# Storing expert outputs in slot order and gathering them per token in attention's turns

**Profile.** The page is one execution under the profiler, slowest core; times in us unless marked ns, Lnnn a source line. Parts: engine busy times, 40 slices in busy tenths (PEclk is TensorE's granted clock), DMA queues, the critical chain, the costliest instruction groups (busy, mean ns, idle before and its releaser), DMA issues.

```text
span 520.5 us, 11828 instructions
## 1 busy us (share of the span) xinstructions
PE 440.5 (85%) x3682; PEld 285.2 (55%) x3683; DVE 357.8 (69%) x1255; ACT 287.5 (55%) x571; POOL 222.0 (43%) x273
## 2 busy tenths in 40 slices
PE   7897999999995267888898898677989999999930
PEld 7652666766763145555555564454536666766610
DVE  4876567777777376887887875666825777677756
ACT  1773565665654256788787875561025665656520
POOL 8805367677644022135225112120054667776230
PEclk9688999999999578999999997996799999999995
DMA  7901011111100500000000000002011111112027
GB/s 220 331 6 42 20 47 45 50 43 48 44 27 32 161 2 2 1 3 2 3 0 0 1 1 3 0 2 82 0 42 31 52 40 46 47 48 43 24 65 202
DMA packets 24020, 24.17 MB, mean 46 GB/s; under 512 B 3817, under 2 KB 18801, under 8 KB 23986
## 3 DMA queue, kind: packets, MB, share of 16 engines
q1 hardware_dynamic: 18690, 12.95, 8.4%
q0 software_dynamic: 5296, 10.78, 7.5%
HBM read 15.43 MB, written 8.26 MB: 46 GB/s over the span
## 4 chain that ended last, share of the span: by engine, by line
PE 63%; DVE 15%; ACT 8%; DMA 5%; issue 4%; POOL 2%; SPq 1%; DVEq 0%; POOLq 0%; ACTq 0%
PE bank L558 15%; PE bank L576 12%; PE bank L567 6%; PE bank L557 5%; DVE mx L1234 4%; DMA yk<-y_scratch 2%; ACT early L910 2%; PE bank L526 2%; PE bank L1145 2%; PE bank L1020 2%; ACT wide L902 2%; PE bank L1081 2%; PE bank L1042 2%; PE bank L1063 2%; PE bank L549 2%
## 5 line engine op out<-in xcount | busy, mean ns | idle before, releaser
L304 POOL DMA_INDIRECT xg<-xn_scratch,slot_u x78 | 75.5, 967 | 80.3 <-DVE slot_u L721 45.3
L311 POOL DMA_INDIRECT y_scratch<-yo,dest_u x78 | 77.2, 990 | 64.8 <-ACT yo L432 50.8
L558 PE MATMUL bank<-w1s,xT 128*128 x156 | 87.8, 645 | 0.0
L576 PEld LDWEIGHTS bank<-w2c,hT 128*128 128x128 f32 x624 | 75.6, 192 | 21.5 <-issue 21.3
L576 PE MATMUL bank<-w2c,hT 128*128 x624 | 76.4, 275 | 2.2 <-ACT hT L439 1.5
L1234 DVE TENSOR_REDUCE mx<-bank 128x4 f32<-128x1024 f32 (+1 forms) x48 | 58.5, 1221 | 19.0 <-PE bank L1051 19.0
L757 DVE BATCH_NORM_STATS2 st<-wide 128x6 f32<-128x512 f32 x78 | 50.2, 685 | 30.9 <-ACT wide L417 30.2
L910 ACT ACTIVATE early<-bank 128x768 f32<-128x768 f32 x64 | 51.8, 812 | 23.6 <-PE bank L1071 23.1
L439 ACT COPY hT<-bank 128x1024 f32<-128x1024 f32 (+1 forms) x40 | 39.6, 991 | 36.1 <-PE bank L567 36.1
L417 ACT ACTIVATE wide<-bank 128x1024 f32<-128x1024 f32 (+1 forms) x40 | 39.9, 998 | 9.5 <-PE bank L558 7.7
L567 PE MATMUL bank<-ident,wide 128*128 128x128 f32 x312 | 41.2, 274 | 2.4 <-ACT wide L417 2.4
(11 more groups left out here) (273 smaller groups left out, 852.1 us busy)
## 6 DMA issues: line engine op xcount, KB each, us to landing
yk<-y_scratch SPq DMA_DIRECT2D x32, 128.0 KB, 2.3
w1s<-in_L_ffn_W_dram SPq DMA_DIRECT2D x1, 2048.0 KB, 15.5
xn_scratch<-xn SPq DMA_DIRECT2D x2, 1024.0 KB, 7.6
xg<-xn_scratch,slot_u POOLq DMA_INDIRECT x78, 2.5
y_scratch<-yo,dest_u POOLq DMA_INDIRECT x78, 2.3
out_dram<-xs SPq DMA_DIRECT2D x8, 128.0 KB, 2.0
g2b<-in_L_ffn_g_dram POOLq DMA_DIRECT2D x1, 512.0 KB, 5.9
early<-in_L_attn_Wq_dram SPq DMA_DIRECT2D x1, 64.0 KB, 9.4
```

The lines of the kernel that those rows point to most:

```text
L304: pool.indirect_dma_start(out=xg[:, u, :], out_offset=None, in_=xn_dram, in_offset=bass.IndirectOffsetOnAxis(ap=slot_u[:, n:n + 1], axis=0 ...
L311: pool.indirect_dma_start(out=y_dram, out_offset=bass.IndirectOffsetOnAxis(ap=dest_u[:, 2 * p + j:2 * p + j + 1], axis=0), in_=yo[:, p % 2 ...
L558: last = pe.matmul(bank[1 + 2 * u + j][:], xT[:, u, j, :], w1s[:, bass.ds(e * FF, FF)], start=False, stop=True)
L576: last = pe.matmul(bank[7][:, j * DIM:(j + 1) * DIM], hT[:, u, j, c * P:(c + 1) * P], w2c[:, bass.ds(e * (FC * DIM) + c * DIM, DIM)], star ...
```

**Timings so far.**

| | before |
|---|---|
| time, median of 3 runs | 529.06 us (526.17 to 530.53) |
| profiled execution, its own time | 522.27 us |
| its span in the profile | 520.5 us |
| PE busy | 440.5 us (85%) |
| DVE busy | 357.8 us (69%) |
| ACT busy | 287.5 us (55%) |
| POOL busy | 222.0 us (43%) |
| gathers `xg<-xn_scratch` (L304, GpSimd) | 78, 75.5 us busy, 2.5 us from issue to landing |
| scatters `y_scratch<-yo` (L311, GpSimd) | 78, 77.2 us busy, 2.3 us from issue to landing |
| plain loads `yk<-y_scratch` (L292, SyncE) | 32, 128 KB each, 2.3 us from issue to landing |

**Computes.**

```python
x = x + 0.5 * ffn(layernorm(x))       # expert stage f1
x = x + attn(layernorm(x))            # attention
x = x + 0.5 * ffn(layernorm(x))       # expert stage f2

def ffn(x):                           # E = 8 experts, K = 2 per token, F = 512
    p = softmax(x @ Wr + br)
    probs, idx = top_k(p, 2); probs = probs / probs.sum(-1)
    h = layernorm(relu(x @ W1[e] + b1[e])) * g1[e] + be1[e]
    y = layernorm(relu(h @ W2[e] + b2[e])) * g2[e] + be2[e]
    return sum over the token's two experts of probs * y
```

**Change tried.** In stage f1 the output tiles are stored by SyncE as they lie, in slot order, one plain transfer per pair; GpSimd issues only the gathers of the loop. SyncE's loads for stage f1 are gone. In attention GpSimd reads the rows of each token with indirect DMAs (four per batch: 2 tiles of tokens times 2 choices), by the token's slot number `posi`: batches 0 and 1 ahead of turn 0, batch t+2 at the end of turn t. The computation of `dest` is left out in f1. GpSimd's turns are unrolled in full. Stage f2 is as before.

```diff
-        posi = sb("posi", [P, TOPK * TT], I32)
+        posi = sb("posi", [P, TOPK * TT], U32)
...
         def moe_sync(...)
+            if first:
+                for p in range(PAIRS):
+                    k = min(2, SLOT_TILES - 2 * p)
+                    sp.wait_ge(S["yf"], p + 1)
+                    sp.dma_start(y_dram[2 * p * P:(2 * p + k) * P, :].rearrange("(j p) d -> p j d", p=P), yo[:, p % 2, 0:k, :]
+                                 ).then_inc(S[f"yst{p % 2}"], 16)
+                return
...
         def moe_gpsimd(...)
+            if first:
+                for p in range(PAIRS - 4):
+                    pool.wait_ge(S["xTp"], p + 3)
+                    for j in tiles[p + 4]:
+                        gather(2 * p + 8 + j, 2 * (p % 2) + j)
+                return
...
-                    act.wait_ge(S[f"yst{u}"], (m - u) * 16)
+                    act.wait_ge(S[f"yst{u}"], (m - u) * (8 if first else 16))
...
-            step(dve.scalar_tensor_tensor(dest_f[:], slot_f[:], 0.0, spare[:], ALU.is_equal, ALU.mult))
-            dve.tensor_tensor(dest_u[:], dest_f[:], slot_f[:], ALU.add).then_inc(S["dest"], 1)
+            if not first:
+                step(dve.scalar_tensor_tensor(dest_f[:], slot_f[:], 0.0, spare[:], ALU.is_equal, ALU.mult))
+                dve.tensor_tensor(dest_u[:], dest_f[:], slot_f[:], ALU.add).then_inc(S["dest"], 1)
...
         def att_gpsimd(pool, S):
+            def rows(b):
+                if b >= 2:
+                    pool.wait_ge(S[f"yld{b % 2}"], b // 2 * 64)
+                for t in (2 * b, 2 * b + 1):
+                    for k in range(TOPK):
+                        c = k * TT + t
+                        pool.indirect_dma_start(out=yk[:, k, t, :], out_offset=None, in_=y_dram[0:SLOT_TILES * P, :],
+                                                in_offset=bass.IndirectOffsetOnAxis(ap=posi[:, c:c + 1], axis=0)
+                                                ).then_inc(S[f"yld{b % 2}"], 16)
...
-            def turn(t, par):
+            pool.wait_ge(S["yst0"], 8 * PAIRS)
+            pool.wait_ge(S["yst1"], 8 * PAIRS)
+            rows(0)
+            rows(1)
+            for t in range(BATCH + 3):
                 A_, B_, C_, D_ = stages_of(t)
                 if A_:
                     pool.wait_ge(A["var"], t + 1)
                     pool.tensor_tensor(ars[:], ave[:], neg_half[:, 0:2], ALU.pow).then_inc(A["rs"], 1)
...
+                    combine(t + 1)
...
+                if t + 2 < BATCH:
+                    rows(t + 2)
...
-            turns(pool, turn)
...
         def early_combine(b):
-                dve.wait_ge(S[f"yld{b}"], 32)
+                dve.wait_ge(S[f"yld{b}"], 16 * 2 * TOPK)
```

More of the change, by code:

```diff
@@ L158, in build @@
         posf = sb("posf", [P, TOPK * TT])
-        posi = sb("posi", [P, TOPK * TT], I32)
-        hi_i = sb("hi_i", [P, TOPK * TT], I32)
+        posi = sb("posi", [P, TOPK * TT], U32)
+        hi_i = sb("hi_i", [P, TOPK * TT], U32)
         hi_f = sb("hi_f", [P, TOPK * TT], BF16)
@@ L273, in build, with moe_sync @@
         NMASK = 18
-        def moe_sync(sp, S, first, last):
+        def moe_sync(sp, S, first):
             sp.wait_ge(S["xn"], TT)
@@ L292, in moe_sync @@
                     sp.dma_start(yk[:, k, 2 * b:2 * b + 2, :], rows_k[:, k, 2 * b:2 * b + 2, :]).then_inc(S[f"yld{b % 2}"], 16)
[L293 to L296, removed]
+            for b in range(BATCH):
+                sp.wait_ge(S["comb"], 2 * b + 2)
+                sp.dma_start(out[b].rearrange("(u p) d -> p u d", p=P), xs[:, 2 * b:2 * b + 2, :]).then_inc(s_out, 16)
         def moe_gpsimd(pool, S, first):
@@ L693, in moe_vector @@
             step(dve.tensor_copy(posi[:], posf[:]))
-            step(dve.tensor_scalar(hi_i[:], posi[:], 7, None, ALU.arith_shift_right))
+            step(dve.tensor_scalar(hi_i[:], posi[:], 7, None, ALU.logical_shift_right))
             step(dve.tensor_copy(hi_f[:], hi_i[:]))
@@ L854, in att_gpsimd, with combine @@
         def att_gpsimd(pool, S):
[L855 to L860, removed]
+            def rows(b):
[7 more added lines that the diff above has]
+                                                ).then_inc(S[f"yld{b % 2}"], 16)
+            def combine(b):
+                hold_pool(S[f"yld{b % 2}"], b // 2 * 64 + 64)
+                y = yk[:, :, 2 * b:2 * b + 2, :]
+                pool.tensor_tensor(y, y, gate[:, :, 2 * b:2 * b + 2, None].to_broadcast([P, TOPK, 2, DIM]), ALU.mult).then_inc(S["pcomb"], 1)
                 hold_pool(S["pcomb"], b * 2 + 1)
@@ L863, in combine @@
                 hold_pool(S["pcomb"], b * 2 + 2)
-                x2 = xs[:, bass.ds(b * 2, 2), :]
+                x2 = xs[:, 2 * b:2 * b + 2, :]
                 pool.tensor_tensor(x2, x2, ysum[:], ALU.add).then_inc(S["comb"], 1)
@@ L877, in turn @@
                     pool.tensor_tensor(ars[:], ave[:], neg_half[:, 0:2], ALU.pow).then_inc(A["rs"], 1)
-                if A_ and not (isinstance(t, int) and t in (0, BATCH - 1)):
+                if A_ and t not in (0, BATCH - 1):
                     pool.wait_ge(A["xn"], t + 1)
-                    combine(t + 1, 1 - par)
-                if D_ and not (isinstance(t, int) and t == BATCH + 2):
+                    combine(t + 1)
+                if D_ and t != BATCH + 2:
                     pool.wait_ge(A["msq"], t - 2)
                     pool.tensor_tensor(orr[:], oms[:], neg_half[:, 0:2 * HEADS], ALU.pow).then_inc(A["rms"], 1)
-                if isinstance(t, int) and t == BATCH + 1:
+                if t + 2 < BATCH:
+                    rows(t + 2)
+                if t == BATCH + 1:
                     F = sems["f2"]
@@ L1400, in _ @@
             for k in sems:
-                moe_sync(sp, sems[k], k == list(sems)[0], k == list(sems)[-1])
+                moe_sync(sp, sems[k], k == list(sems)[0])
             sp.wait_ge(s_out, 16 * BATCH)
```

**Estimate beforehand.** TensorE, busy 99.58 of 100 us, was taken to bound the first loop, so no gain there. The 529.06 us base plus 4.9 us at the hand-over, later turns free, gave 534.0 us, 0.9% slower; range 530 to 539 us.

**Effect.** Run time stayed within half a per cent, up by 0.48%.

| | before | after |
|---|---|---|
| time, median of 42 runs each | 526.48 us (521.35 to 532.24) | 529.08 us (524.27 to 534.84) |
| ratio after / before | | 1.0048, 95% interval 1.0027 to 1.0069 |
| in us, ratio times 526.48 | | +2.5 (1.4 to 3.6) |

The change makes the kernel about half a per cent slower. The 529.06 us that stood ahead of the prediction were the median of the first three of these 42 runs, 2.6 us above the median of all. The profiled execution of after took 535.01 us and had TensorE at 0.894 of full clock on average, the profiled one of before took 522.27 us at 0.923; so the two spans (533.2 and 520.5 us) are not compared, only pieces of them.

The account below looks back on a forecast made before the run.

Parts of the forecast that it names:

- the hand-over: Between the first expert loop and attention: eight gathers in GpSimd's queue start the first power 4.9 us late.
- the later turns: Attention's turns after the first: four gathers need 5.1 us and fit before the next power at 292.34 us, costing nothing.
- everything behind it shifts: From attention's first power to the kernel's end: the whole 4.9 us delay is passed on to the time.
- TensorE's clock as a small addition to the loss: Around the hand-over: low clock may last somewhat longer with a longer idle, allowed a fraction of a microsecond.
- The loop gives nothing: First expert loop: TensorE is busy 99.58 of 100 us, so taking indirect issues off GpSimd gains nothing.
- the last store with GpSimd's start behind it: At the hand-over: last tile ready at 165.47 us, its store down near 168.1, about 2.6 us, then GpSimd's gathers start.
- The landing of a gather: At the hand-over: batch 0's fourth gather starts near 172.0 us and lands 2.5 us later, at 174.5 instead of 171.1.
- case for "not slower": Second batch's gathers and power overlap waste in attention's first turns, scatter queueing saves more: 529 us; within 1%, chance 0.48.

**Why the prediction was half right.**

The prediction named the direction and the place of the loss, and added it up too high: 534.0 us against 529.08 us. Of the 4.9 us between them 2.6 us are the base that it started from; 0.9 us are the hand-over, priced at 4.9 us where the traces have 4.04 us; 0.2 us are the later turns, counted as nothing; and about 1.3 us are the step "everything behind it shifts" by the whole hand-over, with TensorE's clock as a small addition to the loss. The measured loss was 2.5 us (1.4 to 3.6).

**The loop gives nothing: right.** It held that relieving GpSimd in the first expert loop earns nothing because TensorE is busy 99.58 of 100 us there. GpSimd's busy time in these 100 us fell from 62.0 to 27.4 us, and a round stayed at 5.6 us. In two traces at nearly the same clock, of both kernels with matmuls added that fill TensorE's wait at the hand-over, stage f1 took 123.06 us with scatters and 123.08 us with plain stores.

**The cause is the hand-over to attention: right.** The main cause of the loss is that the eight indirect gathers of batches 0 and 1, 1.25 us apart, stand in GpSimd's queue between the last store and the first power of attention. From the last output tile to that power it took 7.97 us before and 12.01 us after, 4.04 us more. Batch 0's four gathers cost 3.66 us more than the two plain loads that SyncE issued, batch 1's four held the power back 1.11 us longer behind batch 0's combine, and the plain store gave back 0.73 us against the scatters. With all gathers of attention replaced by plain loads (which add up other rows than each token's own) the loss was gone: -0.4 us (-2.2 to +1.3) against before. With only the eight at the hand-over replaced in this way, and the 24 in the turns kept, the hand-over was 6.62 us and the kernel was level with before (1.0005, interval 0.9963 to 1.0046). With the kernel before delayed by 4.0 us at this place, with no gathers at all, it was slower by 4.9 us (3.3 to 6.7), and with 12.4 us by 14.2 us (10.5 to 17.7).

**The size at the hand-over was too large, 4.9 us for 4.04.** The term that was mis-sized most is the last store with GpSimd's start behind it. It was priced like a plain load, 2.6 us to landing plus a start, so that the first gather came 2.7 us behind the last tile; it measured 2.29 us, of which the transfer took 1.52 us. The rest is small: eight gathers took 9.69 us from the first start to the last end where 9.9 us were counted, and the power followed 0.03 us behind the last, not 0.2 us. The landing of a gather was priced at 2.5 us; from the start of the fourth gather (175.77) to the VectorE instruction that waited for it (178.39) it was 2.62 us, issue included. The Trainium skill, DMA: Bandwidth & Descriptors, section "Anatomy of one DMA", gives a fixed cost of about 2.0 us for a transfer issued by GpSimd and 436 GB/s for the data, an estimate of 2.15 us for a 64 KB gather. The trace is 0.5 us above that.

**The later turns: right.** A turn has room for four gathers: GpSimd still waited 4.18 us for VectorE before the next power. In the two traces with the wait filled, three turns at full clock were 55.90 us after and 56.14 before.

**From hand-over to end: too high.** It passed the hand-over on whole, plus a little for the clock. The traces' own sum is 4.04 - 0.24 = 3.8 us; 42 runs of each say 2.5 us (1.4 to 3.6). Waiting at this place is not seen to be absorbed: both pure delays show in full. Nor do the loop or the later turns give 1.3 us back. What is left is TensorE's clock, and here the account is bookkeeping on the runs, not an experiment. Low-clock time is twice (1 minus the mean granted clock) times the span, since the clock is either full or half. It averaged 89.3 us in 47 executions of before (taken beside the experiments) and 89.1 us in 39 of after, a difference of -0.2 plus or minus 2.6 us. The hand-over alone, though, holds more of it after than before, 10.8 against 6.5 us, by windows of before and then of after (us, busy by engine with counts, clock, DMA share, GB/s):

```profile
165.47:173.44 7.97, 0.00 (x0) 0.00 (x0) 4.00 (x14) 1.49 (x3) 1.38 (x3) 0.59 0.40 115
```

```profile
169.73:181.74 12.01, 0.00 (x0) 0.00 (x0) 4.00 (x14) 1.49 (x3) 7.56 (x9) 0.55 0.16 44
```

So about 4.5 us fewer fell elsewhere. From execution to execution of one and the same kernel, 1 us of low clock goes with 0.30 us of time (146 executions of eight kernels), which makes -1.3 us, and 3.8 - 1.3 = 2.5 us. The same sum, the change of the hand-over plus 0.30 us for each us of low clock outside it, each against the runs of before beside it, gives 13.5 us for the delay of 12.4 us (14.2 measured), 3.5 for the delay of 4.0 us (4.9), -0.6 with all loads plain (-0.4) and 0.1 with eight gathers replaced (+0.3). All lie inside their intervals, which are wide, and the low clock of each hand-over is from one profile. Why the changed kernel had fewer low-clock spells elsewhere, and whether the change brings this about or it is scatter between series of runs, stays open: no run separates the two.

**The time named, 534.0 us, also started too high.** It was added to 529.06 us, the median of three runs; the median of 42 was 526.48 us. A loss of 4.9 us on that would have been 531.4 us. The range of 530 to 539 us missed 529.08 us by the two errors together: laid on 526.48 us, the same range would have begun at 527.4 us and held it, and so it would have with the loss at its right size on 529.06 us. The prediction's case for "not slower", in which waste in the first turns hides the gathers, named 529 us, and that is nearly the measured time by luck: it meant no loss on a base of 529.06 us, and the loss was 2.5 us. A forecast of half a per cent from three runs that spread over 4.4 us needs a range that starts lower.

**What to carry to other kernels.**

Where several indirect transfers stand in a row, price them by their issue on GpSimd as well as by their landing: here 1.25 us for each 64 KB, one after another, so eight took 9.7 us, where two plain transfers of 128 KB had landed 2.7 us behind their start. Before moving such issues out of a loop, ask what they cost there: here GpSimd had time to spare in the loop, and at the hand-over every engine waited for it. Place them where the engine would wait anyway, as the 24 in the turns do here, and let nothing that the next stage needs stand behind them. The power that attention waited for stood behind four gathers that it did not need. At a hand-over, add up from the last product to the first instruction of the next stage in both versions, and take the base from more than three runs when the effect is under 1%.

**What the runs showed of the hardware that was not expected.**

Low clock that fell on waiting cost nothing that could be seen, and removing it gained nothing. Forty-two matmuls that nothing needs, put into TensorE's 10.5 us wait in the kernel before, lowered the low-clock time from 88.5 us in the runs of before beside them to 79.2 us an execution, yet the ratio was 1.0021 (0.9988 to 1.0055), or +1.1 us, of which 0.9 us lie outside the span. Windows of that kernel show TensorE at 0.92 of its clock from 175 to 187 us, and the clock falling behind them all the same (us, busy of TensorE's matmuls and weight loads, VectorE, ScalarE and GpSimd with counts, clock, DMA share, GB/s):

```profile
175.00:187.00 12.00, 5.43 (x28) 2.77 (x27) 7.39 (x31) 2.69 (x7) 0.80 (x2) 0.92 0.52 147
187.00:199.00 12.00, 10.94 (x99) 7.10 (x99) 6.30 (x8) 6.13 (x11) 3.55 (x7) 0.50 0.01 2
```

In the 12 us from 187 on TensorE had 0.50 of its clock, 1.2 GHz, with attention's first turns at work. The runs have 0.30 us of time per us of low clock from execution to execution of one kernel and, for the 9 us taken away here, none. The Trainium skill, TensorE: Matmul & The Clock Gate, section on terms, puts the penalty of low-clock time, at half clock, at half of it. Both figures measured here are below that.

The same hand-over can be followed by different clocks. The changed kernel and the kernel before with a 4 us delay in front of the first power have the last tile (169.73 and 169.76) and the power (181.74 and 181.75) at the same places; windows of the changed and then of the delayed kernel:

```profile
192.00:212.00 20.00, 16.12 (x145) 11.71 (x145) 13.04 (x35) 9.28 (x16) 8.27 (x12) 0.50 0.06 15
```

```profile
192.00:212.00 20.00, 14.34 (x179) 10.61 (x179) 14.42 (x37) 11.45 (x18) 6.55 (x14) 0.84 0.01 2
```

The clock was 0.50 against 0.84 in the same 20 us, with 145 and 179 matmul records done. These are two kernels, and the first has gathers in these turns. But the changed kernel with TensorE's wait filled has them too, and its first three turns took 43.48 us at a mean clock of 0.80, where those of the changed kernel itself took 46.85 us at 0.68; in all eight profiles of this case they lie between 43.5 and 46.9 us. A single profile of this stretch says less than the change is worth.
